# Reordering the head of a language-model tower on every engine, and scaling the up product ahead of the activation

## The diff under test

On TensorE, both halves of tile 0's output product come ahead of the last MLP's up product (before: one half behind the up product, one behind the down product), the last turn of tile 0 comes ahead of the MLP's turn, and three more warming matmuls stand ahead of the second transposes. On ScalarE, the copies of h1 and of the transposed values become separate halves and are placed singly, and the activation of tile 0 moves behind tile 1's second quantisation. On GpSimd, tile 0's shift comes ahead of tile 1's last deviation. On VectorE, the orders follow; the up product is scaled straight from PSUM (`up_scaled`) and the activation multiplied in afterwards, where before the activation was scaled first (`up_factor`); and the two last additions of tile 1 come behind all four scalings.

```diff
@@ -317,8 +317,8 @@
             _, (t_last, l_last) = phases(LAST_SLOT)
             rstd(t_last, ln_mlp(l_last))
             rstd(0, LN_LAST)
+            head_shift(0)
             rstd(1, LN_LAST)
-            head_shift(0)
             head_shift(1)
             add_out(0)
             add_out(1)
@@ -401,10 +401,9 @@
                     a.activation(half(xb[:, t, :], h), psum[:, PAIR_H1[t] + h, :], ACT.Identity, bias=shift[:, t, :],
                                  scale=rs[:, t, :]).then_inc(s("xb_done", t), 1)
 
-            def copy_h1(t):
-
-                for h in range(2):
-                    a.copy(half(h0[:, t, :], h), psum[:, PAIR_H1[t] + h, :]).then_inc(s("h1_copied", t), 1)
+            def copy_h1(t, h):
+
+                a.copy(half(h0[:, t, :], h), psum[:, PAIR_H1[t] + h, :]).then_inc(s("h1_copied", t), 1)
 
             def quantise(t, m):
                 act.wait_ge(s("qr_done", t), m + 1)
@@ -413,11 +412,10 @@
                 a.activation(xs[m][t][:, :], xs[m][t][:, :], ACT.Identity, bias=round_up, scale=qr[:, t, m:m + 1])\
                     .then_inc(s("rounded", t), 1)
 
-            def copy_turned(t, m):
-                for h in range(2):
-                    act.wait_ge(s("turned", t), 2 * m + h + 1)
-                    a.activation(half(q_t[m][t][:, :], h), halves((PAIR_U if m else PAIR_G) + h), ACT.Identity,
-                                 bias=minus_offset).then_inc(s("copied", t), 1)
+            def copy_turned(t, m, h):
+                act.wait_ge(s("turned", t), 2 * m + h + 1)
+                a.activation(half(q_t[m][t][:, :], h), halves((PAIR_U if m else PAIR_G) + h), ACT.Identity,
+                             bias=minus_offset).then_inc(s("copied", t), 1)
 
             def gate_silu(t):
                 act.wait_ge(s("gs_done", t), 1)
@@ -436,23 +434,30 @@
                     .then_inc(s("i_rounded", t), 1)
 
             _, m = phases(LAST_SLOT)
+            last_input(0)
             mlp_input(*m)
-            last_input(0)
             hidden(*m)
+            head_norm(0)
+            copy_h1(0, 0)
+            copy_h1(0, 1)
             last_input(1)
-            head_norm(0)
-            copy_h1(0)
             quantise(0, 0)
-            copy_turned(0, 0)
+            copy_turned(0, 0, 0)
+            copy_turned(0, 0, 1)
             head_norm(1)
             quantise(0, 1)
-            copy_h1(1)
-            copy_turned(0, 1)
+
+            copy_h1(1, 0)
+            copy_turned(0, 1, 0)
+            copy_turned(0, 1, 1)
             quantise(1, 0)
-            copy_turned(1, 0)
+            copy_h1(1, 1)
+            copy_turned(1, 0, 0)
+            quantise(1, 1)
             gate_silu(0)
-            quantise(1, 1)
-            copy_turned(1, 1)
+            copy_turned(1, 0, 1)
+            copy_turned(1, 1, 0)
+            copy_turned(1, 1, 1)
             gate_silu(1)
             quantise_inter(0)
             copy_inter(0)
@@ -701,7 +706,8 @@
             def product(t, m, h):
 
                 if h == 0:
-                    pe.wait_ge(s("h1_copied", t), 2)
+
+                    pe.wait_ge(s("h1_copied", t), m + 1)
                 pe.wait_ge(s("copied", t), 2 * m + h + 1)
                 for k in range(h * KV // 2, (h + 1) * KV // 2):
                     last = t_.matmul(psum[:, (BANK_UP if m else BANK_GATE)[t], :], q_t[m][t][:, k * P:(k + 1) * P],
@@ -730,14 +736,14 @@
             output_seed(1, 1)
             mlp_biases(*m)
             norm_bias(BANK_TURN3, ln2_b[:, m[1]:m[1] + 1])
+            last_turn(0)
             mlp_turn(*m)
-            last_turn(0)
-            mlp_up(*m)
             pe.wait_ge(s("loaded_wout"), 16)
             output_product(0, 0)
+            output_product(0, 1)
+            mlp_up(*m)
             mlp_down(*m, 0)
             mlp_down(*m, 1)
-            output_product(0, 1)
             output_seed(1, 2)
             output_seed(1, 3)
             last_turn(1)
@@ -751,6 +757,7 @@
             turn_q(0, 0)
             product(0, 0, 0)
             product(0, 0, 1)
+            keep_warm(3)
             turn_q(0, 1)
             product(0, 1, 0)
             turn_q(1, 0)
@@ -1071,15 +1078,19 @@
                 if h:
                     last.then_inc(s("ln_stats", t), 1)
 
+            def smoothed_half(t, h):
+
+                dve.wait_ge(s("xb_done", t), h + 1)
+                tt(half(xs[0][t][:, :], h), half(xb[:, t, :], h), half(inv_g[:, :], h), ALU.mult)\
+                    .then_inc(s("xs_done", t), 1)
+
             def smoothed(t, m):
 
                 if m:
                     tt(xs[1][t][:, :], xb[:, t, :], inv_u[:, :], ALU.mult).then_inc(s("xs_done", t), 1)
                 else:
                     for h in range(2):
-                        dve.wait_ge(s("xb_done", t), h + 1)
-                        tt(half(xs[0][t][:, :], h), half(xb[:, t, :], h), half(inv_g[:, :], h), ALU.mult)\
-                            .then_inc(s("xs_done", t), 1)
+                        smoothed_half(t, h)
 
             def largest(t, m):
 
@@ -1101,16 +1112,16 @@
                 v.scalar_tensor_tensor(gs[:, t, :], psum[:, BANK_GATE[t], :], qs[:, t, 0:1], s_g[:, :],
                                        ALU.mult, ALU.mult).then_inc(s("gs_done", t), 1)
 
-            def up_factor(t):
-
-                dve.wait_ge(s("sl_done", t), 1)
-                v.scalar_tensor_tensor(uf[:, t, :], sl[:, t, :], qs[:, t, 1:2], s_u[:, :], ALU.mult, ALU.mult)\
-                    .then_inc(s("uf_done", t), 1)
+            def up_scaled(t):
+
+                dve.wait_ge(s("up_done", t), 1)
+                v.scalar_tensor_tensor(uf[:, t, :], psum[:, BANK_UP[t], :], qs[:, t, 1:2], s_u[:, :],
+                                       ALU.mult, ALU.mult).then_inc(s("uf_done", t), 1)
 
             def inter_product(t):
                 dve.wait_ge(s("uf_done", t), 1)
-                dve.wait_ge(s("up_done", t), 1)
-                tt(it[:, t, :], psum[:, BANK_UP[t], :], uf[:, t, :], ALU.mult).then_inc(s("inter_step", t), 1)
+                dve.wait_ge(s("sl_done", t), 1)
+                tt(it[:, t, :], sl[:, t, :], uf[:, t, :], ALU.mult).then_inc(s("inter_step", t), 1)
 
             def inter_clip(t):
                 dve.wait_ge(s("inter_step", t), 1)
@@ -1139,31 +1150,32 @@
                 dve.wait_ge(s("inter_step", t), 6)
                 ts(ixs[:, t, :], ixs[:, t, :], qir[:, t, :], round_up, ALU.mult, ALU.add).then_inc(s("i_rounded", t), 1)
 
-            def output(t):
-                for h in range(2):
-                    dve.wait_ge(s("down_done", t), h + 1)
-                    v.scalar_tensor_tensor(half(od[t][:, :], h), psum[:, PAIR_DOWN[t] + h, :], qis[:, t, :],
-                                           half(s_d[:, :], h), ALU.mult, ALU.mult).then_inc(s("od_done", t), 1)
-                    if h >= POOL_HALVES[t]:
-                        dve.wait_ge(s("od_done", t), h + 1)
-                        tt(half(oo[t][:, :], h), half(od[t][:, :], h), half(h0[:, t, :], h), ALU.add)\
-                            .then_inc(s("o2_done", t), 1)
+            def output_scaled(t, h):
+                dve.wait_ge(s("down_done", t), h + 1)
+                v.scalar_tensor_tensor(half(od[t][:, :], h), psum[:, PAIR_DOWN[t] + h, :], qis[:, t, :],
+                                       half(s_d[:, :], h), ALU.mult, ALU.mult).then_inc(s("od_done", t), 1)
+
+            def output_added(t, h):
+                dve.wait_ge(s("od_done", t), h + 1)
+                tt(half(oo[t][:, :], h), half(od[t][:, :], h), half(h0[:, t, :], h), ALU.add)\
+                    .then_inc(s("o2_done", t), 1)
 
             _, m = phases(LAST_SLOT)
             mlp_stats(*m)
             last_stats(0)
             mlp_centred(*m)
             last_centred(0)
+            last_norm(0)
             mlp_norm(*m)
-            last_norm(0)
             head_stats(0, 0)
+            head_stats(0, 1)
+            aggregate(0, LN_HEAD, 2)
             last_stats(1)
             last_centred(1)
-            head_stats(0, 1)
-            aggregate(0, LN_HEAD, 2)
+            dve.wait_ge(s("loaded_ffn"), 16 * len(ffn_loads))
+            smoothed_half(0, 0)
             last_norm(1)
-            dve.wait_ge(s("loaded_ffn"), 16 * len(ffn_loads))
-            smoothed(0, 0)
+            smoothed_half(0, 1)
             largest(0, 0)
             scale(0, 0)
             inverse(0, 0)
@@ -1183,7 +1195,7 @@
             scale(1, 1)
             inverse(1, 1)
             gate_scaled(0)
-            up_factor(0)
+            up_scaled(0)
             inter_product(0)
             inter_clip(0)
             inter_smoothed(0)
@@ -1191,7 +1203,7 @@
             gate_scaled(1)
             inter_scale(0)
             inter_inverse(0)
-            up_factor(1)
+            up_scaled(1)
             inter_product(1)
             inter_clip(1)
             inter_smoothed(1)
@@ -1199,8 +1211,12 @@
             inter_scale(1)
             inter_inverse(1)
```

(8 more changed lines are left out.)

## The computation

```python
h = tok_ref(x, W, b)                                   # (8, 256, 1024)
h = h + attn_ref(layernorm(h), Win, ..., Wout, bout)   # 4 layers: conv + MLP, then layernorm and Wout
h = h + ffn_ref(layernorm(h), w_gate, w_up, w_down, scales)
# ffn_ref, on x in bf16:
qg, sg = dynamic_quant(x, inv_gate)      # x*inv_smooth; scale = max|.|/127 per row; round
qu, su = dynamic_quant(x, inv_up)
gate_out = (qg @ w_gate.T) * sg * s_wgate
up_out   = (qu @ w_up.T) * su * s_wup
inter = clip(silu(gate_out) * up_out, -10, 10).astype(bf16)
qi, si = dynamic_quant(inter, inv_inter)
out = (qi @ w_down.T) * si * s_wdown
```

## The kernel as it stood

| | |
|---|---|
| median of 3 runs | 112.87 us (112.33 to 113.03) |
| profiled execution, its own time | 111.92 us |
| its span, slowest core | 109.8 us (cores 108.9 to 109.8) |
| granted clock of TensorE, mean of a core | 0.974 to 0.989 |
| busy: TensorE / VectorE / ScalarE / GpSimd | 86.5 / 84.2 / 37.5 / 31.4 us |
| chain that ended last, shares | VectorE 41%, TensorE 36%, ScalarE 8%, issue 5%, GpSimd 4%, DMA 3% |

### One profiled run, no edit

One profiled execution on the slowest core, in us unless ns is written; L12 is line 12 of the kernel. 1 busy time (PEld: TensorE's weight loads), 2 busy tenths in 40 slices (PEclk: granted clock), 3 DMA queues, 4 the chain that ended last, 5 costly groups with the idle time before them and its releaser, 6 DMA issues.

```text
span 109.8 us, 1511 instructions; the slowest of 8 cores (108.9 to 109.8 us)
## 1 busy us (share of the span) xinstructions
PE 86.5 (79%) x493; PEld 58.6 (53%) x493; DVE 84.2 (77%) x295; ACT 37.5 (34%) x79; POOL 31.4 (29%) x51
## 2 busy tenths in 40 slices
PE   0399999988998979898898989999846469757520
PEld 0129745833896759686776778977313125422200
DVE  5889997989985687676967685627499995989790
ACT  1456202300402212314040404030947997743300
POOL 4670453321024167314233232303106000000530
PEclk9999999999999999999999999999999967999998
DMA  2399999767989668999999700000000000000054
GB/s 33 71 284 241 272 335 309 256 196 173 293 251 296 214 237 198 160 152 176 158 173 167 128 6 6 0 0 0 0 0 0 0 0 0 0 0 9 0 220 162
DMA packets 5770, 14.20 MB, mean 129 GB/s; under 512 B 1537, under 2 KB 1793, under 8 KB 5378
## 3 DMA queue, kind: packets, MB, share of 16 engines
q0 software_dynamic: 1584, 7.34, 30.3%
q1 hardware_dynamic: 3888, 6.72, 21.0%
q10 hardware_dynamic: 290, 0.04, 0.4%
HBM read 16.17 MB, written 1.05 MB: 157 GB/s over the span
## 4 chain that ended last, share of the span: by engine, by line
DVE 41%; PE 36%; ACT 8%; issue 5%; POOL 4%; DMA 3%; ACTq 1%; DVEq 0%
PE psum L530 6%; PE psum L484 5%; PE psum L548 4%; POOL rs L265 4%; PE psum L637 4%; DVE ur L943 3%; DVE st_row L896 3%; PE psum L477 3%; DVE mv L901 3%; DMA tok_row<-in_rows 3%; PE psum L584 3%; DVE ui L946 2%; DVE rdiag L912 2%; PE psum L571 2%; DVE n L906 2%
## 5 line engine op out<-in xcount | busy, mean ns | idle before, releaser
L265 POOL TENSOR_TENSOR rs<-mv,half_exp 128x1 f32<-128x1 f32 x22 | 13.2, 610 | 37.1 <-DVE mv L901 37.1
L530 PE MATMUL psum<-rdiag,n 128*128 128x128 f32 x36 | 8.6, 320 | 3.2 <-DVE rdiag L912 2.9
L343 ACT COPY z<-psum 128x128 f32<-128x128 f32 x8 | 2.1, 266 | 24.4 <-PE psum L530 24.4
L256 POOL DMA_INDIRECT part<-in_tok_table,tok_rows x8 | 7.8, 980 | 8.1 <-DMA part<-in_tok_table,tok_rows 5.8
L584 PE MATMUL psum<-w,hid 128*128 128x128 f32 x64 | 10.1, 286 | 0.0
L484 PE MATMUL psum<-part,ident 128*128 128x512 f32 x20 | 9.6, 620 | 0.0
L571 PE MATMUL psum<-z,w 128*128 128x128 f32 x64 | 9.2, 286 | 0.4 <-ACT z L343 0.4
L530 PEld LDWEIGHTS psum<-rdiag,n 128*128 128x128 f32 x36 | 5.4, 188 | 7.0 <-DVE rdiag L912 6.9
L584 PEld LDWEIGHTS psum<-w,hid 128*128 128x128 f32 x64 | 8.2, 191 | 1.5 <-ACT hid L348 1.5
L571 PEld LDWEIGHTS psum<-z,w 128*128 128x128 f32 x64 | 7.8, 191 | 0.8 <-ACT z L343 0.5
L314 POOL TENSOR_TENSOR part<-part,h 128x512 f32<-128x512 f32 x2 | 2.5, 1266 | 18.3 <-DVE part L1145 18.3
(11 more groups left out here) (161 smaller groups left out, 198.1 us busy)
## 6 DMA issues: line engine op xcount, KB each, us to landing
w<-in_w SPq DMA_DIRECT2D x8, 256.0 KB, 6.0
wg<-in_wg POOLq DMA_DIRECT2D x1, 1024.0 KB, 10.7
wu<-in_wu POOLq DMA_DIRECT2D x1, 1024.0 KB, 16.8
wd<-in_wd POOLq DMA_DIRECT2D x1, 1024.0 KB, 21.9
out<-part SPq DMA_DIRECT2D x4, 256.0 KB, 2.2
win<-in_win SPq DMA_DIRECT2D x1, 512.0 KB, 5.9
wout<-in_wout SPq DMA_DIRECT2D x1, 512.0 KB, 11.3
inv_g<-in_inv_gate SPq DMA_DIRECT2D x1, 512.0 KB, 10.4
```

Of the source, the lines that this page charges most:

```text
L256: g.indirect_dma_start(part[t][k][:, :], None, d["tok_table"].rearrange("k r v -> (k r) v"), bass.IndirectOffsetOnAxis(ap=tok_rows[:, t * ...
L265: g.tensor_tensor(rs[:, t, :], mv[:, t, 1:2], half_exp[:, 0:1], ALU.pow).then_inc(s("ln_rstd", t), 1)
L530: return t_.matmul(psum[:, bank, 0:P], src[:, t, :], rdiag[:, t, :], start=False, stop=True, skip_group_check=True)
```

## Expected

It took the last third as bound by a chain alternating between VectorE and ScalarE, with gaps on TensorE. Gains of 0.65, 0.35 and 0 to 0.1 us sum to 1.0 to 1.1, giving 111.8 us, range 110.9 to 113.0.

## Timing with the edit

The edit saved 1.6% of the run time.

The changed kernel takes 110.73 us (median, 110.67 to 110.82) against 112.6 us (112.31 to 113.03) before, where a fourth execution, 112.31 us, has joined the three whose median was 112.87 us: a ratio of 0.984, with a 95% interval of 0.981 to 0.987. It is faster by 1.87 us, and just outside the predicted range of 110.9 to 113.0 us.

The account below looks back on a forecast made before the run.

Parts of the forecast that it names:

- most of the early gain lost behind the warming matmuls: Front: seven warming matmuls, 1.67 us, end near 82.4, so tile 0's transposes start almost as before (82.50), despite 1.7 us earlier statistics.
- 0.3 us at the shift and half a copy: Tile 1: normalisation no longer waits 0.3 us for its shift; half its 1.06 us copy moves into a ScalarE gap.
- scaling the up product ahead of the activation: End of kernel: 0.77 us scaling leaves the chain between activation and product, saving 0.65 us for tile 0, 0.35 for tile 1.
- the tail: Last additions: the 0.91 us addition shrinks to about 0.7, with a small wait against it; gain nothing to 0.1 us.
- way to slower: Seven warming matmuls at half clock after TensorE's idle stretch take 3.3 us; transposes 1.6 us later; time 113.6 us.
- way to faster: Front: if warming matmuls and tile 0's transposes do not collide, the early gain survives and the time is about 111.1 us.

## Afterwards

### Why the prediction was wrong

The direction was right, the size was not: 111.8 us was predicted, 1.0 to 1.1 us less than the 112.87 us then known, and 110.73 us was measured, 1.87 us less than 112.6. The main cause of the gain is that the stretch from the last MLP's statistics to the last addition, the path, fell from 38.03 to 35.73 us on cores at full clock, by 2.30 us. Two parts carry most of it. With the activation scaled first again, all else as changed, the end came 1.24 us later and the time was 112.09 us. With the old order of the front put back on every engine, from the last MLP to tile 0's first quantisation, the end came 1.04 us later and the time was 112.81 us. The first of these the prediction had counted; the second it had written off.

**The step that failed: most of the early gain lost behind the warming matmuls.** The prediction let the seven warming matmuls behind tile 1's output product hold tile 0's transposes at their old time. It named 0.3 us at the shift and half a copy as what stays, but its sum, 0.65 + 0.35 + 0 to 0.1 us, holds neither: the front stood in it at nothing, and was worth 1.04 us on the path. The warming matmuls do end after tile 0's rounding, and the transposes do wait for them: they come 0.63 us earlier, half of the 1.28 us by which tile 0's rounding is earlier. But that wait costs the chain of tile 1, which sets the end, next to nothing. This chain goes from tile 1's statistics on VectorE, by GpSimd's shift, to tile 1's normalised input on ScalarE, and from there by four passes of VectorE to the activation. VectorE's program puts tile 1's statistics right behind tile 0's first scale. That scale came 1.28 us earlier (0.9 was forecast), and so they came earlier too, though tile 1's own output product ended 1.2 us later. Core 7 before:

```profile
81.00 0.16 DVE L1097 RECIPROCAL qr<-qs 128x1 f32<-128x1 f32 x1
81.09 1.27 DVE L1070 BATCH_NORM_STATS2 st_wide<-psum 128x6 f32<-128x512 f32 x2
...
84.50 1.45 ACT L401 ACTIVATE xb<-psum,shift,rs 128x512 bf16<-128x512 f32 x2 [0.30 <-POOL shift L308]
```

On core 6 after, which starts 0.54 us later, the statistics begin at 80.34 us and take 1.46 us, as they now wait 0.19 us for the second half of tile 1's output product. The normalised input moved from 15.62 to 14.57 us: 1.28 less 0.19, and less 0.05 us at ScalarE. With the old front put back it went to 15.62 again and all that follows ended 1.04 us later. With three of the seven warming matmuls taken away (110.66 us) the transposes came 0.57 us earlier, tile 1's normalised input only 0.05 us, as ScalarE then waited 0.41 us for the shift: that 0.05 us is all that the warming matmuls cost the chain. The profile before had a sign of this, the 0.30 us in the last row above: ScalarE waited there for the shift, not for the copies of the transposed values.

A neighbour on VectorE probably delays the shift further. GpSimd's power took 0.55 us with tile 0 and 1.40 us with tile 1, where VectorE was multiplying at the same time (core 6 after; start, duration, engine, line):

```profile
81.97 1.16 DVE L1090 TENSOR_TENSOR part<-xb,inv_u 128x1024 f32<-128x1024 bf16 x1
82.13 1.40 POOL L265 TENSOR_TENSOR rs<-mv,half_exp 128x1 f32<-128x1 f32 x1 [4.50 <-DVE mv L908]
```

It took 1.40 us before the change as well, so it explains none of the difference, and no run took the multiplication away. The Trainium skill, page "SBUF — State Buffer", section "Who interferes with whom", says that a VectorE tensor_tensor with both inputs in SBUF contends with GpSimd's reads; the trace agrees: GpSimd's operation ended 0.40 us after VectorE's.

**The right step: scaling the up product ahead of the activation.** The 0.77 us scaling was to leave the chain, giving 0.65 us at tile 0, after 0.1 us lost to the activation's new place behind a quantisation, and 0.35 us more at tile 1. With the old front put back, where these terms stand alone, the activation of tile 0 ended 0.26 us later than in the kernel before; the product of tile 0 came 0.46 us earlier, that of tile 1 1.00 us earlier. So the sum of the two terms, 1.00 us, was right, but by luck: tile 0 gave less than forecast and tile 1 more. In the full change the activation of tile 0 ended 0.78 us earlier, as the front is earlier, and the scaling saved 0.72 us there and 0.54 us more at tile 1.

**A mis-sized term: the tail.** From the first scaling of tile 1's output to the last addition it took 3.08 us before and 2.81 us after; 0 to 0.1 us was forecast, 0.26 us came. No run put the tail back, so this is read from the traces alone. Added up: 0.78 + 0.72 + 0.54 + 0.26 = 2.30 us.

**What the forecast would have been worth.** With the old front the path was 1.26 us shorter than before (36.77 against 38.03 us), near the 1.0 to 1.1 us of the sum. Yet the time was 112.81 us, a ratio of 0.998 (0.996 to 1.001) to the kernel before: no gain. In the profiled execution three cores ran the gate products of tile 0 and three others its down product at half clock, and in each of the other ten five to eight cores have a mean granted clock below 0.988. With the old front and five warming matmuls ahead of tile 0's last transposes, no core lost the clock in the down product and the time was 111.70 us.

**A term that was missing: TensorE's clock at the end.** As the chain of VectorE and ScalarE got shorter, TensorE stood idle for longer ahead of tile 0's last transposes, 1.48 instead of 1.20 us (core 7 before, then core 6 after):

```profile
98.47 0.38 PE L715 MATMUL psum<-ident_half,ixs 128*128 128x128 f16 x4 [1.20 <-ACT ixs L435]
...
99.42 1.90 PE L724 MATMUL psum<-wd,qi_t 128*128 128x512 bf16 x8 [0.57 <-ACT qi_t L430]
```

```profile
97.24 0.38 PE L721 MATMUL psum<-ident_half,ixs 128*128 128x128 f16 x4 [1.48 <-ACT ixs L433]
...
98.19 2.71 PE L730 MATMUL psum<-wd,qi_t 128*128 128x512 bf16 x8 [0.57 <-ACT qi_t L428]
```

On four of eight cores the granted clock then stood at half in all or part of the down product of tile 0, which took 2.7 to 3.4 us instead of 1.90 and put the end of these cores back by 0.94 to 1.29 us. With five matmuls put into that gap all eight cores ended at 35.7 us, and the time was 110.39 us; none or one of eight cores had a mean granted clock below 0.988 in its four executions, where four or five had without them. So about 0.3 us was given back there, hardly more than the times can tell apart. It was not the full loss: of the three cores with the longest span after, 108.6 us each, one kept the clock and had reached the head late. The prediction's way to slower, half clock in the seven warming matmuls, did not occur: they took 1.67 us after as before. (Its price of 113.6 us does not follow from its terms: 111.8 and 1.6 us make 113.4.) Its way to faster, 111.1 us if the warming matmuls did not collide with the transposes, tied the gain to the wrong condition: they did collide, and most of the gain survived.

The clock also helped. Before the change seven of eight cores ran some of tile 0's gate or up products at half clock, at a cost of at most 0.3 us at the end; with the new front they all ran at full clock. Which part keeps it there was not separated: the idle 1.64 us between the warming matmuls and tile 0's transposes is gone, and three warming matmuls were added ahead of the next ones. With the old front put back and those three kept, three of eight cores had the half clock again in the first products, and three of eight did with five warming matmuls in the tail as well.

What stays open is which engine's new order in the front brings the 1.04 us, as they were put back together, and the exact share of each part in the time, as against the path. The single parts do not add up even on the path: put back one at a time, the front, ScalarE's new order (0.65 us) and the scaling (1.24 us) make more than 2.30 us together. The time is that of the slowest of eight cores, and it mixes the path with the moment at which a core reaches the head and with the clock that it was granted.

### What to carry to other kernels

When an earlier step runs into a wait on one engine, ask which chain goes through that wait before writing the gain off: here one tile's transposes were held, while the other tile's statistics, which decided, moved with a different engine's queue. A wait's bracket in the profile (0.30 us for the shift) tells which of two producers was last before the change, and taking the suspected blocker away (three warming matmuls) tells what it costs after it (0.05 us). And when the engines around TensorE get faster, look at the gaps that this opens in TensorE, and at the clock behind them on every core.

### What was unexpected about the hardware

TensorE's clock at the end was lost on more cores where the gap ahead of tile 0's last transposes was longer, and it differed between cores that ran the same program. In the profiles of these kernels, the number of cores whose down product of tile 0 fell to half clock was 0 of 8 after 0.32 us, 0 of 8 after 0.57, 0 of 8 after 1.20, 3 or 4 of 8 after 1.48 (three kernels) and 6 of 8 after 2.20 us. The work ahead of the gap differs between these kernels as well, so the length of the gap alone is not shown to decide. The Trainium skill, page "TensorE: Matmul & The Clock Gate", section "What's actually happening", calls this no boost but a gate: throttled is the default state and activity releases it. The trace agrees: five matmuls whose results nobody reads, 1.24 us of work in the gap, brought four cores from half clock to full. So ScalarE's new order, which shortens the path by 0.65 us but lengthens this gap from 0.57 to 1.48 us, moved the time by only 0.15 us (110.88 us without it, 110.73 us with it), no more than the spread.
